# A shared expert computed beside the first attention unit's maxima, and loads moved to earlier stages

## The chip, the core and the metric

The kernel runs on one core of one Trainium2 chip. The metric is the device time of one execution in microseconds; several executions give a median. The engines are called PE (TensorE, with PEld for its weight loads), DVE (VectorE), ACT (ScalarE), POOL (GpSimd) and SP (SyncE, which here only issues DMAs). They run side by side, each through its own instructions in order, and wait for one another on semaphores.

## What is computed

Two layers, each with an attention-like branch `s` and a gating branch `g`. The change touches the gating branch of the first layer, a mixture of 32 experts with a shared expert `z` that every one of the 4096 tokens passes:

```python
xn = _layernorm(x, axis=-1)
s = _L0_attn_ref(xn, ...)
g = _silu(_L0_ffn_ref(xn, ...))
x = x + s * g
...
def _forward(x, wg, w1, w2, w3, sw1, sw2, sw3):
    ...
    y = jnp.zeros((N + 1, DIM), x.dtype).at[buf_tok].add(out.reshape(E * cap, DIM))[:N]
    z = jax.nn.silu(xf @ sw1) * (xf @ sw3) @ sw2
    return (y + z).reshape(shape)
```

All sizes here are 128 wide: `xf` is 4096 x 128, `sw1`, `sw3` and `sw2` are 128 x 128. The second layer is a state-space scan with a small routed network as its gate.

## The kernel before

Everything is laid out by hand for each engine; the order of the work is the order of the calls in the five engine programs, and what crosses between engines is a semaphore. Tokens are handled in NB = 8 blocks of 512. The stages, in time order:

1. The opening: load x, normalise (S0), transpose (XNT), the router's logits, the smoothed copy of x (XC, which lies in the memory of YM), queries and keys as three bf16 parts to DRAM, values, and on VectorE the choice of experts and the rows of their buffers (to L745, semaphore rows_done).
2. The attention over 32 units (a head of a batch). Each unit has 32 chunks of maxima: PE's `max_scores` (L1565) writes a chunk of 1024 scores into one of two buffers of two PSUM banks (banks 4 to 7), VectorE's `unit_max` (L751) reduces it. Then come 64 score matmuls (L1610), exponentials on ScalarE (L1184) and the weighing of values (L1583). PE starts with `max_chunk` for CHUNKS + AHEAD = 42 chunks (L1594), that is the first unit and ten chunks of the second, and only then starts the scores; from there the maxima of later units are dealt out between scores. GpSimd makes each unit's values and splits its maxima (`values`, `largest`), and from the 17th unit on scatters the tokens to the experts' buffers.
3. SP's queue around the start of the attention: the query and key stores, then `load_unit` for units 0 to 3 (12 DMAs each), then at L464 the store of XC to xct_d (2 MB, semaphore xct_st), the first maxima row, and the groups of units with their stores and loads.
4. The experts: 32 rounds on PE, ScalarE and VectorE (L1632 to L1665), with SP loading tokens and weights and storing each expert's output (L514).
5. The shared expert, eight blocks, in loops of two blocks per trip: PE multiplies XNT by two of the three weights in EW[0] (L1682, L1683), ScalarE takes the Silu of one product (L1229), VectorE multiplies it by the other (L797), PE projects (L1675), VectorE copies the result into YM (L790). Its weights are the 33rd load of expert weights. At the same time GpSimd begins to gather the experts' outputs for the tokens (L1473; 16 gathers a block, two blocks ahead of their use).
6. The tail of the first layer, eight blocks in a software pipeline written out without loops: `normalise` (L823), residual, normalisation, feed-forward, `combine` (L855, adds the gathered rows to YM), the gate, then the second layer's projections. Its loads are `load_attn` (L526 to L528); the second layer's constants (CONSTS1: win, wp, wo1, r1, io1, and alog, sc_aff) are loaded by SP after the first two blocks' loads. VectorE (L886) and PE (L1763) wait for all of these constants ahead of the tail.
7. The scan of the second layer and its output.

`after(eng, sem, count)` waits for a semaphore unless the count is not positive; `hold` is the same on SP. `repeat` writes a body out once and loops over the rest.

Of the kernel before, what the change touches and what calls it, by code (L numbers as in the profile page):

```python
# [113 lines left out]
def build(nc, a, out):  # L114
# [3 lines left out]
    with ExitStack() as ctx:  # L118
# [169 lines left out]
        x_ld = [sem(f"x_ld{i}") for i in range(NB // 2)]  # L288
# [50 lines left out]
        z_ld, fw_ld = [sem(f"z_ld{i}") for i in range(4)], sem("fw_ld")  # L339
# [10 lines left out]
        def aff1(i):  # L350
# [3 lines left out]
        mh_ready, sg_done, hh_done, mo_ready, ym_done, g_done, x1_done = (  # L354
            sem(n) for n in ("mh_ready", "sg_done", "hh_done", "mo_ready", "ym_done", "g_done", "x1_done"))
# [10 lines left out]
                                              wa[0].rearrange("p t c -> p (t c)"), wa[3].rearrange("p t c -> p (t c)"))]  # L366
        QPARTS, KPARTS = halves16[0:3], halves16[3:6]
# [33 lines left out]
        def _(sp):  # L401
# [6 lines left out]
            def load_x(i):  # L408
                half = slice(2 * TB * i, 2 * TB * (i + 1))
                sp.dma_start(X[:, half, :], x_v[:, half, :]).then_inc(x_ld[i], 16)  # L410
# [60 lines left out]
            def group(k, last=False, clear=False):  # L471
                for w in range(4):
# [35 lines left out]
            for e in range(E):  # L508
                refill_tokens(e + 6)
                if e + 4 <= E:  # L510
# [68 lines left out]
            def load_pair(s, i):  # L579
                k = GP * s + i  # L580
                sp.dma_start(XG[s % 2][i].rearrange("p (t c) -> p t c", t=2), xg[:, 2 * k:2 * k + 2, :]).then_inc(z_ld[i], 16)
                sp.dma_start(ZG[s % 2][i].rearrange("p (t c) -> p t c", t=2), zg[:, 2 * k:2 * k + 2, :]).then_inc(z_ld[i], 16)
# [32 lines left out]
            for s in range(1, GROUPS1):  # L615
                for i in range(GP):
                    hold(z_ld[i], 32 * s)
# [11 lines left out]
        def _(v):  # L629
# [4 lines left out]
            def stats_x(j):  # L634
                if j % 2 == 0:
                    v.wait_ge(x_ld[j // 2], 16)
# [149 lines left out]
            def shared_out(j, w):  # L786
                v.wait_ge(mo_ready, E + j + 1)
                if isinstance(j, int) and j == 0:
                    v.wait_ge(xct_st, 16)
                v.tensor_copy(YM[:, bass.ds(TB * j, TB), :], PS[:, 4 + w, :].rearrange("p (t d) -> p t d", d=D)).then_inc(ym_done, 1)  # L790

            def shared(k):
                for w in range(2):
                    j = 2 * k + w
                    v.wait_ge(sg_done, E + j + 1)
                    after(v, mo_ready, E + j - 1)
                    v.tensor_tensor(HH[w][:, :], SG[w][:, :], PS[:, 2 + w, :], ALU.mult).then_inc(hh_done, 1)  # L797
                    if not (w == 0 and isinstance(k, int)):
                        shared_out(j - 1, 1 - w)
            repeat(v, NB // 2, shared)  # L800
            shared_out(NB - 1, 1)


# [1220 lines left out]
```

## Time and profile before

| | us |
|---|---|
| median of three runs | 2232.33 (2227.75 to 2234.72) |
| the profiled execution | 2227.2 |
| its span, first to last instruction | 2224.3 |
| mean granted TensorE clock | 0.924 |

The profile is of one execution. Times are microseconds from the first instruction. A row of the timeline is start, duration, engine, line, operation, output <- inputs, shape and count, and in brackets how long the engine had idled and what released it. The chain of waits goes back from the last instruction, at each step to what released it.

### The profile page before, as it was taken

The numbers are of one execution on the slowest core, as the hardware profiler recorded it, in microseconds if no ns is written. First come the engines' busy times: TensorE is split into PE (matmuls) and PEld (weight loads), VectorE is DVE, ScalarE is ACT, GpSimd is POOL, SyncE is SP. The second block draws the span as 40 slices with busy tenths as digits, with TensorE's granted clock in tenths as the row PEclk, the third lists the DMA queues.
The fourth block names the chain that finished last, engine by engine and source line by source line (L and its number), as shares of the span: only waits on it lengthen the run. The fifth ranks groups of instructions, "written<-read, shape, count | busy, mean of one in ns | idle before, by whom it ended". The sixth has DMA issues, their size and how long they took to land.

```text
span 2224.3 us, 33537 instructions
## 1 busy us (share of the span) xinstructions
PE 1895.7 (85%) x11750; PEld 716.8 (32%) x11750; DVE 1791.1 (81%) x2721; ACT 1446.7 (65%) x2807; POOL 330.5 (15%) x507
## 2 busy tenths in 40 slices
PE   6537999999999999999999999889845666689894
PEld 4211222222222222222222222167623433356563
DVE  4999999999999999999999999133335767478778
ACT  4314888888888888888888888833212233467552
POOL 3000000000001222222222220000235532000000
PEclk9667999999999999999999999999967878789896
DMA  2131121210101111111111110157622232222221
GB/s 78 66 135 34 48 80 47 80 50 25 35 21 42 36 42 44 38 47 37 48 38 42 45 48 9 32 169 206 168 61 76 77 96 71 72 81 57 92 76 38
DMA packets 145702, 143.86 MB, mean 65 GB/s; under 512 B 29414, under 2 KB 124522, under 8 KB 145386
## 3 DMA queue, kind: packets, MB, share of 16 engines
q1 hardware_dynamic: 137194, 124.56, 18.5%
q0 software_dynamic: 8352, 17.29, 2.7%
q8 instruction: 89, 1.46, 0.3%
q14 instruction: 67, 0.55, 0.1%
HBM read 80.99 MB, written 60.03 MB: 63 GB/s over the span
## 4 chain that ended last, share of the span: by engine, by line
PE 68%; DVE 14%; ACT 8%; another core or an unknown queue 4%; issue 4%; DMA 1%; SPq 0%; ACTq 0%; DVEq 0%
PE PS L1583 22%; PE PS L1610 17%; PE PS L1565 8%; DVE mxp L751 5%; PE PS L1657 3%; ACT probs L1184 2%; ACT SG L1169 2%; PE PS L1713 2%; PE PS L1813 2%; PE PS L1831 1%; PE PS L1644 1%; PE PS L1722 1%; PE PS L1758 1%; PE PS L1834 1%
## 5 line engine op out<-in xcount | busy, mean ns | idle before, releaser
L751 DVE TENSOR_REDUCE mxp<-PS 128x1 f32<-128x1024 f32 x1024 | 1203.1, 1219 | 44.5 <-PE PS L1565 29.4
L1184 ACT ACTIVATE probs<-PS 128x512 f32<-128x512 f32 x2048 | 1061.7, 603 | 168.1 <-PE PS L1610 164.6
L1610 PE MATMUL PS<-stacks 51*128 51x512 bf16 x2048 | 615.6, 383 | 28.7 <-ACT probs L1184 16.8
L1565 PE MATMUL PS<-stacks 48*128 48x512 bf16 x2048 | 518.7, 393 | 49.1 <-DVE mxp L751 32.6
L1583 PE MATMUL PS<-probs,VH 128*32 128x512 f32 x4096 | 546.8, 606 | 6.8 <-ACT SG L1169 6.1
L1610 PEld LDWEIGHTS PS<-stacks 51*128 51x128 bf16 x2048 | 154.4, 94 | 682.0 <-ACT probs L1184 612.5
L1473 POOL DMA_INDIRECT VP<-oe_d,ROWI x128 | 132.0, 1031 | 331.0 <-issue 257.2
L1565 PEld LDWEIGHTS PS<-stacks 48*128 48x128 bf16 x2048 | 109.3, 94 | 216.5 <-DVE mxp L751 179.7
L1448 POOL DMA_INDIRECT xe_d<-xn_s,rows_s x128 | 125.4, 980 | 331.5 <-PE PS L1583 297.5
L764 DVE TENSOR_TENSOR stacks<-stacks,PS 128x640 f32<-128x640 f32 x32 | 26.2, 820 | 135.0 <-ACT stacks L1216 135.0
L1583 PEld LDWEIGHTS PS<-probs,VH 128*32 128x32 f32 x4096 | 81.6, 108 | 124.9 <-issue 109.2
L1427 POOL CAST spl<-nmx 128x16 bf16<-128x16 f32 x32 | 6.3, 198 | 566.5 <-DVE nmx L754 480.2
L1657 PE MATMUL PS<-stacks,ews 128*128 128x320 f32 x256 | 76.4, 441 | 5.9 <-DVE stacks L764 4.1
L1713 PE MATMUL PS<-wa,wff 128*128 128x512 f32 x64 | 43.6, 839 | 34.1 <-ACT wa L1239 18.8
L1758 PE MATMUL PS<-stacks,probs 128*128 128x512 f32 x64 | 41.5, 777 | 27.8 <-ACT SG L1277 18.2
L1216 ACT ACTIVATE stacks<-PS 128x640 f32<-128x640 f32 x32 | 22.5, 705 | 59.7 <-PE PS L1657 59.7
L1657 PEld LDWEIGHTS PS<-stacks,ews 128*128 128x128 f32 x256 | 46.0, 189 | 27.3 <-issue 9.0
L1435 POOL COPY VH<-VP 128x128 f32<-128x128 f32 x32 | 10.4, 328 | 277.7 <-PE PS L1583 201.9
L1173 ACT ACTIVATE mT<-PS 48x128 bf16<-48x128 bf16 x32 | 8.6, 268 | 66.1 <-PE PS L1571 66.1
L1644 PEld LDWEIGHTS PS<-ews,stacks 128*128 128x128 f32 x320 | 40.7, 192 | 6.5 <-DVE stacks L764 1.6
L1207 ACT ACTIVATE stacks<-PS 128x640 f32<-128x640 f32 x32 | 22.5, 704 | 30.5 <-PE PS L1636 30.4
L1644 PE MATMUL PS<-ews,stacks 128*128 128x128 f32 x320 | 41.0, 275 | 1.4 <-DVE stacks L770 1.4
(350 smaller groups left out, 1906.0 us busy)
## 6 DMA issues: line engine op xcount, KB each, us to landing
xe_d<-zt SPq DMA_DIRECT2D x16, 640.0 KB
stacks<-xe_d SPq DMA_DIRECT2D x32, 320.0 KB, 3.3
oe_d<-stacks SPq DMA_DIRECT2D x32, 320.0 KB, 2.4
o_d<-SG SPq DMA_DIRECT2D x256, 32.0 KB, 1.6
ews<-in_ew_dram SPq DMA_DIRECT2D x33, 192.0 KB, 2.4
stacks<-ql_d SPq DMA_DIRECT2D x64, 96.0 KB
stacks<-kl_d SPq DMA_DIRECT2D x64, 96.0 KB
probs<-xs_d SPq DMA_DIRECT2D x18, 256.0 KB, 4.0
```

Source lines behind the costliest of these rows:

```text
L751: v.tensor_reduce(mxp[:, n // 2, n % 2:n % 2 + 1], MXB[n % 2].rearrange("p a c -> p (a c)"), X_AX, ALU.max).then_inc(mx_done, 1)
L1169: act.activation(OE[half][:, :], OB, ACT.Copy).then_inc(o_evac, 1)
L1184: act.activation(probs[:, at:at + 512], PS[:, bank_of(u, e), :], ACT.Exp, scale=float(1.0 / np.sqrt(np.float32(DK)))).then_inc(exp_done, 1)
L1448: pool.indirect_dma_start(xe_d, bass.IndirectOffsetOnAxis(rows_s[i][:, n:n + 1], 0), xn_s[i][:, :], None, bounds_check=E * CAP - 1, oob_is ...
L1473: pool.indirect_dma_start(GB[:, t % (2 * TB), n, :], None, oe_d, bass.IndirectOffsetOnAxis(ROWI[:, t, n:n + 1], 0), bounds_check=E * CAP, ...
L1565: mm = pe.matmul(MXB[n % 2][:, i, :], QS[w][o:o + MAXROWS, (n // 2) * P:(n // 2 + 1) * P], KS[w][o:o + MAXROWS, key:key + 512], start=True ...
L1583: mm = pe.matmul(OB[32 * jg:32 * jg + 32, :], VH[w][:, kt, :], probs[:, at:at + 512], start=(kt < 2), stop=(kt >= TCH - 2))
L1610: pe.matmul(PS[:, bank_of(u, e), :], KS[w][o:o + KROWS + 3, kt * P:(kt + 1) * P], QS[w][o:o + KROWS + 3, q0:q0 + 512], start=True, stop=Tr ...
L1644: mm = pe.matmul(o, hhe[w % 2][:, t * P:(t + 1) * P], EW[w][:, 2, :], start=True, stop=True)
L1657: mm = pe.matmul(PS[:, 2 + 2 * m + h, 0:CAP // 2], EW[w][:, m, :], xeT[w % 2][:, h * CAP // 2:(h + 1) * CAP // 2], start=True, stop=True)
L1713: pe.matmul(PS[:, 2 + f % 2, :], wff1[:, f * P:(f + 1) * P], f_(wa[3]), start=True, stop=True).then_inc(f_ready, 1)
L1758: pe.matmul(PS[:, 5 - t % 2, :], PJ_T[:, cols(t)], win[:, 0:2 * DI], start=True, stop=True).then_inc(zx_ready, 1)
```

## The change

- The shared expert is computed in the opening of the attention. PE gets two functions that it calls between the first 42 chunks of maxima: `shared_in` (two matmuls into banks 0 and 2) behind chunks 1, 6, ... 36, `shared_project` (into bank 3) behind chunks 5, 10, ... 35, and once more behind the loop, where PE then waits for the last evacuation. The wait for rows_done moves from chunk 32 to chunk 1.
- ScalarE takes the Silu and copies the second product to SBUF, and copies the projection into YM. Ahead of this it waits for the stores of queries, keys and XC.
- GpSimd multiplies the two, behind `values` of the first three units; `largest(0)` stands between its sixth and seventh product.
- SP loads the shared weights in the opening, all of CONSTS1 but win ahead of the first group of units, and the first expert weights once the shared expert is through. Behind the experts the waits ahead of `load_attn` are new ones, and the wait for the experts' stores stands ahead of win.
- The old shared stage is gone from PE, ScalarE and VectorE. Two sets of load semaphores are merged to make room.

```diff
             load_x(0)
             sp.dma_start(ident[:, :], a["ident"]).then_inc(id_ld, 16)
             for i in range(1, NB // 2):
                 load_x(i)
+            load_weights(sp, E)
...
+            hold(c_ld, 16 * NCONST)
+            for dst, src in CONSTS1[1:]:
+                sp.dma_start(dst, a[src]).then_inc(c_ld, 16)
+            sp.dma_start(alog[:, 0:2, :], a["alog"].partition_broadcast(P)).then_inc(c_ld, 16)
+            sp.dma_start(sc_aff[:, :, :], a["sc_aff"].partition_broadcast(P)).then_inc(c_ld, 16)
             repeat(sp, GROUPS // 4, lambda k: group(k, clear=True))
             loop_only(sp, GROUPS // 4, GROUPS - 1, group)
+            hold(sh_projected, NB)
             for e in range(4):
                 load_weights(sp, e)
...
-                if e + 4 <= E:
+                if e + 4 < E:
                     hold(mo_ready, e + 1)
                     load_weights(sp, e + 4)
                 hold(oe_out, e + 1)
...
                 sp.dma_start(rl_d[:, j * 512:(j + 1) * 512], LS[0][G * j:G * j + G, :]).then_inc(rl_st, 16)
-            hold(oes_st[0], 16 * E // 2)
-            hold(oes_st[1], 16 * E // 2)
-            hold(rl_st, 16 * NB)
...
             hold(xct_st, 16)
+            hold(rl_st, 16 * NB)
+            hold(xt_ready, E)
             load_attn(0)
+            hold(hh_done, E)
             load_attn(1)
-            for dst, src in CONSTS1:
-                sp.dma_start(dst, a[src]).then_inc(c_ld, 16)
-            sp.dma_start(alog[:, 0:2, :], a["alog"].partition_broadcast(P)).then_inc(c_ld, 16)
-            sp.dma_start(sc_aff[:, :, :], a["sc_aff"].partition_broadcast(P)).then_inc(c_ld, 16)
+            hold(oes_st[0], 16 * E // 2)
+            hold(oes_st[1], 16 * E // 2)
+            sp.dma_start(win[:, :], a["win"]).then_inc(c_ld, 16)
...
+            act.wait_ge(ql_st, 48 * NB)
+            act.wait_ge(kl_st, 48 * NB)
+            act.wait_ge(xct_st, 16)
+            for j in range(NB + 1):
+                if j < NB:
+                    act.wait_ge(sh_ready, j + 1)
+                    after(act, sh_product, j - 1)
+                    act.activation(SHG[j % 2], PS[:, 0, :], ACT.Silu)
+                    act.activation(SHV[j % 2], PS[:, 2, :], ACT.Copy).then_inc(sh_gated, 1)
+                if j == NB - 1:
+                    write_rows(0, 1)
+                if j > 0:
+                    act.wait_ge(sh_projected, j)
+                    act.activation(YM[:, TB * (j - 1):TB * j, :], PS[:, 3, :].rearrange("p (t d) -> p t d", d=D), ACT.Copy).then_inc(sh_out, 1)
...
+            def product(j):
+                pool.wait_ge(sh_gated, j + 1)
+                after(pool, sh_projected, j - 1)
+                pool.tensor_tensor(HH[j % 2][:, :], SHG[j % 2], SHV[j % 2], ALU.mult).then_inc(sh_product, 1)
+
-            for u in range(UNITS // 2):
+            for u in range(3):
                 values(u)
-                if u >= 2:
-                    largest(u - 2)
+            for j in range(NB):
+                if j == NB - 2:
+                    largest(0)
+                product(j)
+            for u in range(3, UNITS // 2):
+                values(u)
+                largest(u - 2)
...
+            def shared_in(j):
+                after(pe, sh_gated, j)
+                for bank, n in ((0, 0), (2, 1)):
+                    mm = pe.matmul(PS[:, bank, :], EW[0][:, n, :], XNT[:, j * 512:(j + 1) * 512], start=True, stop=True)
+                mm.then_inc(sh_ready, 1)
+
+            def shared_project(j):
+                pe.wait_ge(sh_product, j + 1)
+                after(pe, sh_out, j)
+                for t in range(TB):
+                    mm = pe.matmul(PS[:, 3, t * P:(t + 1) * P], HH[j % 2][:, t * P:(t + 1) * P], EW[0][:, 2, :], start=True, stop=True)
+                mm.then_inc(sh_projected, 1)
+
+            pe.wait_ge(ew_ld[0], 16)
             for m in range(CHUNKS + AHEAD):
                 max_chunk(m)
-                if m == CHUNKS:
+                if m == 1:
                     pe.wait_ge(rows_done, 1)
                 if m == CHUNKS + 3:
                     turn_max(0, 1)
+                if m % 5 == 1 and m // 5 < NB:
+                    shared_in(m // 5)
+                if m % 5 == 0 and 0 < m // 5 < NB:
+                    shared_project(m // 5 - 1)
+            shared_project(NB - 1)
+            pe.wait_ge(sh_out, NB)
```

Removed with no other trace: the functions `shared`, `shared_out` and `shared_project` of the old stage on VectorE (L786 to L801), ScalarE (L1222 to L1230) and PE (L1669 to L1687), with their semaphore ym_done.

## Rows read from the trace of the kernel before

**Rows 1.** The page, busy time of each engine: us, share of the span, instructions.

```profile
PE 1895.7 (85%) x11750; PEld 716.8 (32%) x11750; DVE 1791.1 (81%) x2721; ACT 1446.7 (65%) x2807; POOL 330.5 (15%) x507
```

**Rows 2.** The timeline, start of the attention.

```profile
144.11 36.28 DVE L751 TENSOR_REDUCE mxp<-PS 128x1 f32<-128x1024 f32 x32
...
146.51 0.61 PE L1565 MATMUL PS<-stacks 48*128 48x512 bf16 x2 [0.52 <-DVE mxp L751]
...
183.93 0.27 ACT L1173 ACTIVATE mT<-PS 48x128 bf16<-48x128 bf16 x1 [66.14 <-PE PS L1571]
...
190.91 3.99 ACT L1184 ACTIVATE probs<-PS 128x512 f32<-128x512 f32 x7 [6.71 <-PE PS L1610]
```

**Rows 3.** Windows: length, busy PE, PEld, DVE, ACT, POOL; granted clock, DMA share, GB/s.

```profile
150.00:160.00 10.00, 5.38 (x18) 0.84 (x18) 10.00 (x10) 0.00 (x0) 0.00 (x0) 0.50 0.31 125
...
191.00:195.00 4.00, 4.00 (x15) 0.75 (x19) 4.00 (x4) 3.76 (x7) 0.00 (x0) 0.50 0.02 7
195.00:199.00 4.00, 4.00 (x24) 0.73 (x16) 2.31 (x3) 2.07 (x4) 0.00 (x0) 0.51 0.00 0
199.00:203.00 4.00, 3.94 (x28) 0.95 (x24) 3.45 (x4) 2.89 (x6) 0.00 (x0) 1.00 0.02 4
```

**Rows 4.** The timeline of VectorE, last expert copy and first tail instruction.

```profile
1590.75 0.28 DVE L770 COPY stacks<-PS 128x128 f32<-128x128 f32 x1
...
1645.08 0.68 DVE L823 TENSOR_TENSOR stacks<-stacks 128x512 f32<-128x512 f32 x1
```

**Rows 5.** The chain of waits in the shared expert, its three longest pieces.

```profile
1599.26 8.84 another core or an unknown queue
1608.25 26.55 another core or an unknown queue
1635.17 5.35 another core or an unknown queue
```

**Rows 6.** The timeline of POOL, first and last of the first 32 gathers.

```profile
1594.74 1.06 POOL L1473 DMA_INDIRECT VP<-oe_d,ROWI  x1 [194.88 <-issue]
...
1635.20 1.00 POOL L1473 DMA_INDIRECT VP<-oe_d,ROWI  x1 [0.31 <-issue]
```

**Rows 7.** The timeline of SP's queue behind the experts.

```profile
1591.46 3.85 SPq L518 DMA_DIRECT2D rl_d<-probs  x8
...
1596.71 1.32 SPq L526 DMA_DIRECT2D stacks<-o_d  x2
...
1602.42 0.50 SPq L547 DMA_DIRECT2D stacks<-in_win_dram  x1
```

**Rows 8.** Windows in the shared expert, columns as in rows 3.

```profile
1608.00:1612.00 4.00, 2.26 (x9) 2.21 (x10) 0.69 (x1) 0.60 (x1) 3.08 (x4) 0.57 0.97 303
1612.00:1616.00 4.00, 3.22 (x4) 0.67 (x2) 0.00 (x0) 0.00 (x0) 3.08 (x4) 0.57 0.22 62
```

**Rows 9.** The page, DMA issues: KB each, median us from issue to landing.

```profile
ews<-in_ew_dram SPq DMA_DIRECT2D x33, 192.0 KB, 2.4
```

**Rows 10.** The chain of waits from 1669 to 1870, shares of that stretch.

```profile
by line: another core or an unknown queue 28.9%; PE PS L1713 12.7%; issue 11.9%; PE PS L1722 7.1%; PE PS L1758 5.8%; ACT L1246 2.6%; ACT L1235 2.6%; DVE YM L855 2.3%; PE PS L1719 2.1%; PE PS L1718 1.9%; DVE wa L817 1.7%; ACT SG L1276 1.5%; 
```

**Rows 11.** Line 464: duration ns, first and last start; time to landing.

```profile
L464 SPq DMA_DIRECT2D xct_d<-YM x1: 361/361/361, 157.9 to 157.9; - x1
...
DMA to landing us min/median/max: 16.8/16.8/16.8
```

**Rows 12.** The chain of waits, matmuls of the shared expert at full clock.

```profile
1590.96 0.86 PE PS L1683 x2
...
1593.54 0.99 PE PS L1675 x8
```

**Rows 13.** The timeline of PE, the same matmuls at half clock.

```profile
1609.74 2.07 PE L1675 MATMUL PS<-ews,HH 128*128 128x128 f32 x8 [5.67 <-issue]
...
1611.60 1.92 PE L1682 MATMUL PS<-XNT,ews 128*128 x2
```

**Rows 14.** Line 1411: duration ns min/median/max, first and last start.

```profile
L1411 POOL COPY YM<-XNT x8: 602/608/610, 17.9 to 41.4; 64x512 f32<-64x512 f32 x8
```

More of the change, by code:

```diff
@@ L286, in build @@
         ones_set = sem("ones_set")
-        x_ld = [sem(f"x_ld{i}") for i in range(NB // 2)]
+        xz_ld = [sem(f"xz_ld{i}") for i in range(4)]
         var_ready, std_ready = sem("var_ready"), sem("std_ready")
@@ L338, in build @@
                              "g_st"))
-        z_ld, fw_ld = [sem(f"z_ld{i}") for i in range(4)], sem("fw_ld")
+        fw_ld = sem("fw_ld")
+        sh_ready, sh_gated, sh_product, sh_projected, sh_out = (
+            sem(n) for n in ("sh_ready", "sh_gated", "sh_product", "sh_projected", "sh_out"))
         yl_ready, pr_ready, s2_done = (
@@ L353, in build @@
         ew_ld = [sem(f"ew_ld{i}") for i in range(4)]
-        mh_ready, sg_done, hh_done, mo_ready, ym_done, g_done, x1_done = (
-            sem(n) for n in ("mh_ready", "sg_done", "hh_done", "mo_ready", "ym_done", "g_done", "x1_done"))
+        mh_ready, sg_done, hh_done, mo_ready, g_done, x1_done = (
+            sem(n) for n in ("mh_ready", "sg_done", "hh_done", "mo_ready", "g_done", "x1_done"))
         zero_st, staged = sem("zero_st"), sem("staged")
@@ L366, in build @@
                                               wa[0].rearrange("p t c -> p (t c)"), wa[3].rearrange("p t c -> p (t c)"))]
+        SHG = [t[:, :] for t in SG]
+        SHV = [wa[1 + 3 * i].rearrange("p t c -> p (t c)") for i in range(2)]
         QPARTS, KPARTS = halves16[0:3], halves16[3:6]
@@ L409, in load_x @@
                 half = slice(2 * TB * i, 2 * TB * (i + 1))
-                sp.dma_start(X[:, half, :], x_v[:, half, :]).then_inc(x_ld[i], 16)
+                sp.dma_start(X[:, half, :], x_v[:, half, :]).then_inc(xz_ld[i], 16)
             load_x(0)
@@ L616, in _ @@
                 for i in range(GP):
-                    hold(z_ld[i], 32 * s)
+                    hold(xz_ld[i], 32 * s + 16)
                     if s >= 2:
@@ L635, in stats_x @@
                 if j % 2 == 0:
-                    v.wait_ge(x_ld[j // 2], 16)
+                    v.wait_ge(xz_ld[j // 2], 16)
                 for t in range(TB):
@@ L783, in _ @@
             expert_out(E - 1, 3, E // 2 - 1)
[L786 to L801, printed above, removed]
             def stats(src, groups, bn, agg):
@@ L851, in combine @@
                 v.wait_ge(ga_ld[j % 2], 64 * TB * (j // 2 + 1))
-                v.wait_ge(ym_done, NB)
+                v.wait_ge(sh_out, NB)
                 for n in range(KTOP):
@@ L1223, in _ @@
                 act.wait_ge(oe_st[half], 64 * UNITS)
-            def shared(k):
-                for w in range(2):
-                    act.wait_ge(mh_ready, E + 2 * k + w + 1)
-                    act.wait_ge(hh_done, E + 2 * k + w - 1)
-                    act.activation(SG[w][:, :], PS[:, w, :], ACT.Silu).then_inc(sg_done, 1)
-            repeat(act, NB // 2, shared)
             def root(what, agg, groups):
@@ L1652, in experts @@
                     pe.wait_ge(xt_out, e + 1)
-                    pe.wait_ge(ew_ld[w], 16 * (k + 1))
+                    pe.wait_ge(ew_ld[w], 16 * (k + (1 if w else 2)))
                     after(pe, hh_done, e)
@@ L1668, in _ @@
             pe.wait_ge(hh_done, E)
-            pe.wait_ge(ew_ld[0], 16 * (E // 4) + 16)
-            def shared_project(j, w):
-                pe.wait_ge(hh_done, E + j + 1)
-                after(pe, ym_done, j - 1)
-                for t in range(TB):
-                    mm = pe.matmul(PS[:, 4 + w, t * P:(t + 1) * P], HH[w][:, t * P:(t + 1) * P], EW[0][:, 2, :], start=True, stop=True)
-                mm.then_inc(mo_ready, 1)
-            def shared(k):
-                for w in range(2):
-                    j = 2 * k + w
-                    pe.wait_ge(hh_done, E + j - 1)
-                    pe.matmul(PS[:, w, :], EW[0][:, 0, :], XNT[:, bass.ds(j * 512, 512)], start=True, stop=True)
-                    pe.matmul(PS[:, 2 + w, :], EW[0][:, 1, :], XNT[:, bass.ds(j * 512, 512)], start=True, stop=True).then_inc(mh_ready, 1)
-                    if not (w == 0 and isinstance(k, int)):
-                        shared_project(j - 1, 1 - w)
-            repeat(pe, NB // 2, shared)
-            shared_project(NB - 1, 1)
+            pe.wait_ge(oe_out, E)
             cols = lambda t: slice(t * P, (t + 1) * P)
```

10 lines of the change are left out of this document (4 added, 6 removed).

## The prediction

> **What bounds the kernel now.** I read the page first: PE is busy for 85% of the span and VectorE (DVE) for 81% [rows 1], most of it in the attention, which the change leaves as it is. It touches the attention's two edges, so I read both from the timeline and the chain of waits.
>
> At the front edge, VectorE reduces the maxima of the first attention unit, 32 reductions from 144.11, 36.28 us in all, so 1.13 us each. PE needs 0.61 us for a chunk and idles 0.52 us until VectorE frees a buffer; ScalarE (ACT) has idled 66.14 us at 183.93. The first exponential starts at 190.91, and from there 32 units follow one another without a gap, so a delay of that start moves all that follows [rows 2]. While PE waits like this its granted clock is 0.50, the 1.2 GHz level; it is at 1.00, 2.4 GHz, only from 199 on, after 8 us of unbroken work [rows 3].
>
> At the rear edge, VectorE's last expert copy ends at 1591.03 and the first tail instruction, L823, starts at 1645.08 [rows 4]. The shared expert fills these 54.05 us, but little of it is work: the chain has three waits on an unknown queue there, 8.84, 26.55 and 5.35 us, 40.7 in all [rows 5]. Beside them GpSimd (POOL) issues its first 32 gathers, from 1594.74 to 1636.20, one every 1.3 us, and the stalls end when they do [rows 6].
>
> **The rear edge: what it gives.** The three parts there vanish: matmuls, products, copies, and the loops that hold them. The 54 us don't all come back, since the tail has waits of its own. SP is one queue in order. The loads of the tail's first two blocks stay behind the last expert's store, the sum of weights and eight stores of L518, so the first, L526, is still issued at 1596.71, and win still behind both blocks at 1602.42 [rows 7]; the new waits on xt_ready, hh_done and the expert stores are already met by then. VectorE and PE wait for win before their first tail instruction. The DMA engines are full until 1612 [rows 8]. What leaves this queue is wp, wo1, sc_aff and smaller ones, some 0.5 MB, which at the 303 GB/s of these rows is 2 us. So the tail can start at about 1610 instead of 1645, 35 us earlier. Bounds: 1606 at the earliest (a 192 KB load lands in 2.4 us [rows 9], so the 322 KB of win in 4.0 if nothing is ahead of it), 1636 at the latest, if the gathers stall the tail as they stalled the shared expert.
>
> Between 1610 and 1636 it runs beside gathers. The tail of before does that from 1669 to 1870, 201 us with 96 gathers (125 us at 1.3 each). Of the chain there, 28.9% is an unknown queue and 11.9% "issue", together 82 us, or 0.65 us per us of gathers [rows 10]. So 26 us of gathers take 17, and I credit 35 - 17 = **18 us**, with 9 and 39 as ends.
>
> Here a rule weighs on the sum. The stalls of the chain are in straight code too [rows 10], at 0.65 against 40.7 of 41.5 us in the loops [rows 5, 6]. The Trainium skill, "Runtime: NRT & Kernel Launch", section "Instruction fetch mechanics", says that instructions are streamed ahead in order and that a taken branch breaks this and forces a fetch. By that rule the stalls would belong to the loops, go with them, and the rear edge would give 35 us; I take the row, and keep the other as a rival.
>
> **The front edge: what it costs.** The eight blocks of the shared expert are dealt into PE's loop over 42 chunks: two matmuls behind chunks 1, 6, ... 36, a projection behind 5, 10, ... 35, the eighth behind the loop, then a wait for the last evacuation. ScalarE's part of it begins with a wait for the store of XC, since YM is the same memory. That store is SP's L464, behind all loads of the first four units. It is issued at 157.89 and takes 16.8 us to land [rows 11], so ScalarE can't start before 174.7. PE, in order, stands at the projection of block 0 behind chunk 5, reached at about 151, and all later chunks stand behind it; VectorE starves too.
>
> Prices. A shared matmul of 512 columns takes 0.86 us at full clock, so a pair 1.7, and a projection 1.0 [rows 12]; at half clock 1.9 for one, 3.6 for a pair, whose ends overlap by 0.2, and 2.1 [rows 13]. ScalarE takes 0.6 us for each of two evacuations of 512 columns, as its exponentials do (seven in 3.99 us [rows 2]). GpSimd's product of two 128x512 tiles isn't in the trace. Its nearest row is the 64x512 copy with one input, 0.61 us [rows 14]; that is the low end, 2.4 (twice for the inputs, twice for the partitions) the high one, and I take 1.2, two passes of the copy. The Trainium skill, "GPSIMD Engine Reference", section 3.1, gives 4497 ns for 2048 elements of this operation, a quarter of which is an estimate of 1.1 us; the sum would be the same.
>
> Then, on the time axis of before: 174.7 + 1.2 (ScalarE) + 1.2 (GpSimd) = 177.1; the projection at half clock, as PE has idled, 179.2; chunk 6, 179.8; the matmuls of block 1, 183.4. Six rounds follow, each of five chunks, a projection and a pair. In a round at full clock VectorE's five reductions take 5.65 us and PE's 1.0 + 0.3 + 1.7 + 0.3 in a row are nearly covered by the two buffered chunks: followed chunk by chunk, 5.9 us. At half clock PE's row is 2.1 + 0.6 + 3.6 + 0.6 and the round 9.8. After the last pair: five chunks at VectorE's pace, the last projection, its evacuation 0.6 and the first score, 6.5 us together.
>
> The clock decides between 5.9 and 9.8. PE's 0.54 busy share from 150 to 160 stayed at 0.50 [rows 3]; a half-clock round is some 86% busy, between that and the 100% of 191 to 199 that raised it. I take two rounds at half and four at full, 43.2 us, so the first exponential comes at 183.4 + 43.2 + 6.5 = 233.1, **42 us** later than 190.91. All rounds at full give 34, all at half about 61; the product's ends move this by 1 us, or by 6 at the high end if every full round waits for it. So 33 to 62.
>
> Edits at about nothing: the wait for rows_done moved to chunk 1 ends at 144.2, where VectorE starts on the maxima anyway; weights and constants loaded earlier are one load in the opening, covered by the row of transposes before the logits, and six issues of SP behind L464, when its next duty is a store after 20 us of attention; GpSimd's unit copies wait behind the products, but unit 3 needs its values three units later; two shorter waits at the expert weights are met long before. What covers them is slack of tens of microseconds; if it fails, a few microseconds at the front.
>
> **Sum.** 42 - 18 = +24 us. The profiled execution took 2227.2 us around a span of 2224.3; its sum is 2251. The median of the three runs is 2232.3, 5 us higher, and I put the sum on it: **2256 us**, slower by 1.1%. About 0.3%, 6.7 us, is what a measurement of this kernel can tell from no change.
>
> **Rivals.** *Free tail*: the stalls are the loops' own, the tail runs unhindered from 1610, and the rear edge gives 35 us: +7, 2239 us. For it: every stall in the shared expert lies in a loop [rows 5]. Against it: straight code stalls as well [rows 10]. Chance 0.18.
>
> *Cold front*: PE stays at half clock through all rounds, since VectorE's pace keeps interrupting it, +61 - 18 = +43, 2275 us. For it: the clock of 0.50 all through 150 to 160 with the same waits; against it: more PE work per round. Chance 0.17.
>
> *Closed gap*, the other side: the tail's first blocks are indeed loaded in the experts, so that L823 follows the last expert copy at once and PE's residual begins at 1591; the 54 us come back whole, and 42 - 54 = -12, 2220 us. It decides once L823 starts within 5 us of the last copy. Against it: SP reaches L526 only after the last expert's store and L518, and nothing in the diff moves it ahead of them. That is also where the change would not do what it says, and my forecast already assumes it doesn't. Chance 0.10.
>
> **Numbers.** The forecast has 0.55. Front 33 to 62 and rear 9 to 39 reach from -6 to +53 us; I take -4 to +52, 2228 to 2284 us, which holds forecast, cold front and free tail but for their outer ends, and leaves out the closed gap. Faster by over 0.3% is the closed gap, 0.10. Within 0.3%, 2226 to 2239, is the lower half of the free tail and the low end of the forecast, 0.14. The rest, 0.76, is slower.
>
> **What would show it.** In the profile after: ScalarE's first shared Silu at about 175, on the heels of L464's landing; a hole of some 25 us in VectorE's L751 from chunk 6 on; rounds of 6 to 10 us with the clock rising in them; the first exponential near 233; units as long as before; L823 about 19 us after the last expert copy, or stalls on an unknown queue soon behind it, until the first 32 gathers are out. I am wrong if the maxima run on without a hole (then the store of XC wasn't what ScalarE waited for), if GpSimd's product takes over 2.4 us, or if the tail's first block passes its gathers without a stall.

## The result and the profile after

The changed kernel takes 2259.5 us (median of 10 runs, 2252.5 to 2290.7) against 2233.0 for the kernel before on the same chip (10 runs): a ratio of 1.0115, 95% interval 1.0094 to 1.0136. It is slower by some 26 us, where 2256 us and slower was predicted. The profiled execution of the changed kernel is one of its longer ones, 2273.7 us around a span of 2271.9; what sets it apart from the median is named below. The ratios here and below leave out executions more than 1.5% above the fastest of their kernel, here the one of 2290.7 us.

The timeline of the changed kernel at the front edge, where rows 2 and 11 stood before (L469 stores XC, L1197 is the shared Silu, L1451 the product, L1611 the projection, L760 the maxima, L1175 the exponentials):

```profile
158.04 0.36 SPq L469 DMA_DIRECT2D xct_d<-YM  x1
...
174.83 1.28 ACT L1197 ACT_TABLE_LOAD   x1 [57.26 <-DMA xct_d<-YM]
176.13 0.60 ACT L1197 ACTIVATE SG<-PS 128x512 f32<-128x512 f32 x1
...
177.30 1.26 POOL L1451 TENSOR_TENSOR HH<-SG,wa 128x512 f32<-128x512 f32 x1 [58.22 <-ACT wa L1198]
...
178.61 2.07 PE L1611 MATMUL PS<-ews,HH 128*128 128x128 f32 x8 [27.77 <-POOL HH L1451]
...
181.26 1.23 DVE L760 TENSOR_REDUCE mxp<-PS 128x1 f32<-128x1024 f32 x1 [28.62 <-PE PS L1572]
...
236.33 1.28 ACT L1175 ACT_TABLE_LOAD   x1
...
237.62 3.54 ACT L1175 ACTIVATE probs<-PS 128x512 f32<-128x512 f32 x7
```

ScalarE begins 0.1 us from where it was forecast, and what released it, in brackets, is the landing of that one store. It begins with a table load of 1.28 us, which the forecast didn't have, so the Silu itself starts at 176.13. VectorE's 28.62 us of idling is the price of the wait, paid once. Then come the rounds. The PE starts of five chunks' first pair lie at 184.87, 192.94, 199.43, 205.92, 215.55, 223.65 and 230.22, so they take 6.5 to 9.6 us. The windows over them show the granted clock going up and down (columns as in rows 3):

```profile
180.00:190.00 10.00, 8.15 (x28) 3.62 (x26) 5.84 (x5) 1.57 (x3) 1.26 (x1) 0.67 0.00 0
190.00:200.00 10.00, 8.15 (x32) 3.19 (x30) 7.11 (x7) 2.04 (x4) 1.27 (x1) 0.91 0.00 0
200.00:210.00 10.00, 6.30 (x31) 2.95 (x30) 9.26 (x9) 2.68 (x6) 2.53 (x2) 0.94 0.00 0
210.00:220.00 10.00, 8.15 (x28) 3.94 (x28) 6.18 (x6) 1.57 (x3) 1.27 (x1) 0.67 0.00 0
```

The first exponential comes at 237.62 against 190.91 [rows 2], 46.7 us later.

The rear edge in the timeline, answering to rows 4, 6 and 7 (L779 is the last expert copy, L529 and L533 to L558 SP's queue, L1480 the gathers, L814 the tail's first block):

```profile
1657.41 0.28 DVE L779 COPY stacks<-PS 128x128 f32<-128x128 f32 x1
1658.12 3.76 SPq L529 DMA_DIRECT2D rl_d<-probs  x8
...
1661.39 1.06 POOL L1480 DMA_INDIRECT VP<-oe_d,ROWI  x1 [216.25 <-DMA oe_d<-stacks]
...
1663.18 1.32 SPq L533 DMA_DIRECT2D stacks<-o_d  x2
...
1669.55 0.46 SPq L558 DMA_DIRECT2D stacks<-in_win_dram  x1
...
1677.35 0.69 DVE L814 TENSOR_TENSOR stacks<-stacks 128x512 f32<-128x512 f32 x1 [19.66 <-issue]
```

The tail begins 19.66 us behind the last copy, not 54.05, so 34.4 us are gained there. The chain of waits shows what follows. Its longest piece comes 7 us into the tail, and more come behind it, three of them shown:

```profile
1684.66 17.28 issue
...
1733.60 6.77 issue
...
1745.36 5.45 another core or an unknown queue
...
1826.82 8.91 another core or an unknown queue
```

From the first tail block to the end it is 594.5 us, against 579.2 before, so 15.3 are given back, and the rear edge nets 19.1.

The last expert copy is 66.7 us later than before, 20 more than the first exponential. The windows of the last attention unit say why: there this execution ran at the lower of the two clock levels, 0.50 (1.2 GHz), for some 60 us:

```profile
1460.00:1480.00 20.00, 18.44 (x67) 2.25 (x63) 0.00 (x0) 10.96 (x22) 0.00 (x0) 0.50 0.22 66
1480.00:1500.00 20.00, 18.66 (x69) 2.46 (x69) 0.00 (x0) 12.25 (x24) 0.00 (x0) 0.50 0.03 7
```

In spans: +46.7 at the front, +20.0 in the last unit, -34.4 and +15.3 at the rear make +47.6, which is 2271.9 less 2224.3.

### The profile page after: what moved, and what is told of

Its sections match the earlier page's. It is cut to its first block, busy times and chain, and to the rows that moved or that the text cites. A ratio compares the mean times of both kernels' runs of the same rounds, so it can differ in the third digit from the quotient of the medians.

```text
span 2271.9 us, 33487 instructions
## 1 busy us (share of the span) xinstructions
PE 1916.3 (84%) x11750; PEld 719.7 (32%) x11750; DVE 1781.9 (78%) x2705; ACT 1456.8 (64%) x2825; POOL 340.5 (15%) x515
## 4 chain that ended last, share of the span: by engine, by line
PE 69%; DVE 12%; ACT 7%; issue 5%; DMA 2%; another core or an unknown queue 2%; SPq 2%; POOL 0%; DVEq 0%; ACTq 0%
PE PS L1590 22%; PE PS L1638 17%; PE PS L1572 8%; DVE mxp L760 4%; PE PS L1685 3%; ACT probs L1175 2%; ACT SG L1160 2%; PE PS L1822 1%; PE PS L1840 1%; PE PS L1723 1%; PE PS L1672 1%; PE PS L1732 1%; PE PS L1768 1%; PE PS L1604 1%
## 5 line engine op out<-in xcount | busy, mean ns | idle before, releaser
L760 DVE TENSOR_REDUCE mxp<-PS 128x1 f32<-128x1024 f32 x1024 | 1204.2, 1219 | 88.9 <-PE PS L1572 73.9
L1175 ACT ACTIVATE probs<-PS 128x512 f32<-128x512 f32 x2048 | 1061.1, 603 | 179.8 <-PE PS L1638 176.5
L1638 PE MATMUL PS<-stacks 51*128 51x512 bf16 x2048 | 624.9, 389 | 27.0 <-ACT probs L1175 14.5
L1590 PE MATMUL PS<-probs,VH 128*32 128x512 f32 x4096 | 560.2, 619 | 6.6 <-ACT SG L1160 5.9
L1572 PE MATMUL PS<-stacks 48*128 48x512 bf16 x2048 | 509.9, 386 | 38.1 <-DVE mxp L760 21.3
L1480 POOL DMA_INDIRECT VP<-oe_d,ROWI x128 | 131.9, 1030 | 339.3 <-DMA oe_d<-stacks 216.2
L1220 ACT ACTIVATE stacks<-PS 128x640 f32<-128x640 f32 x32 | 22.5, 705 | 62.1 <-PE PS L1685 62.1
L1707 PE MATMUL PS<-brow,ones 1*128 1x512 f32 x16 | 11.6, 802 | 45.8 <-issue 23.2
L1273 ACT ACTIVATE SG<-PS 128x256 f32<-128x256 f32 x32 | 12.3, 383 | 50.9 <-remote 28.1
L1672 PEld LDWEIGHTS PS<-ews,stacks 128*128 128x128 f32 x320 | 40.7, 192 | 6.5 <-DVE stacks L773 1.6
```

The source lines that it names most:

```text
L760: v.tensor_reduce(mxp[:, n // 2, n % 2:n % 2 + 1], MXB[n % 2].rearrange("p a c -> p (a c)"), X_AX, ALU.max).then_inc(mx_done, 1)
L1175: act.activation(probs[:, at:at + 512], PS[:, bank_of(u, e), :], ACT.Exp, scale=float(1.0 / np.sqrt(np.float32(DK)))).then_inc(exp_done, 1)
L1480: pool.indirect_dma_start(GB[:, t % (2 * TB), n, :], None, oe_d, bass.IndirectOffsetOnAxis(ROWI[:, t, n:n + 1], 0), bounds_check=E * CAP, ...
L1572: mm = pe.matmul(MXB[n % 2][:, i, :], QS[w][o:o + MAXROWS, (n // 2) * P:(n // 2 + 1) * P], KS[w][o:o + MAXROWS, key:key + 512], start=True ...
L1590: mm = pe.matmul(OB[32 * jg:32 * jg + 32, :], VH[w][:, kt, :], probs[:, at:at + 512], start=(kt < 2), stop=(kt >= TCH - 2))
L1638: pe.matmul(PS[:, bank_of(u, e), :], KS[w][o:o + KROWS + 3, kt * P:(kt + 1) * P], QS[w][o:o + KROWS + 3, q0:q0 + 512], start=True, stop=Tr ...
```

## The experiments

Eleven runs. Every ratio is to the kernel before on the same chip, with its 95% interval.

**The changed kernel again.** To see whether the last unit's fall of the clock belongs to the change. No edit.

> The changed kernel once more, unchanged, for a second profile. Theory (the fall of the granted clock to 0.50 in the last attention unit, with its 20 us, belongs to that one execution): here the last unit runs at 1.00 as in the kernel before, the last expert copy comes near 1637 us instead of 1657.7, and the time is near 2255 us; the hole of 28 us in the maxima is there all the same, first exp near 237. Rival (the fall belongs to the change): the last unit runs at 0.50 again and the time is near 2270 us.

Measured: 2250.9 us (two runs), ratio 1.0110 (1.0069 to 1.0152). The profiled span is 2246.4 us. The first exponential is at 237.01, the last copy ends at 1634.08, and the clock in the last unit is 1.00:

```profile
1460.00:1480.00 20.00, 16.19 (x104) 3.58 (x101) 0.00 (x0) 17.62 (x35) 0.00 (x0) 1.00 0.24 71
```

So the changed kernel doesn't always show the fall. That it has nothing to do with the change isn't shown: 3 of its 12 executions on record took 2270 us and more, at mean granted clocks of 0.901 to 0.915, and of the kernels below 2 of 10 with the early store and 4 of 10 with the first of the earlier tails lie 13 us and more above the rest, at 0.905 to 0.913. None of the 61 of the kernel before took more than 2241.4. Where the clock fell in the executions without a profile isn't known.

Without the fall the spans add up as follows: the last copy is 43.1 us later than before (46.1 at the first exponential, less 3.0 by which the attention was shorter), the tail's start 19.56 us behind it gains 34.5, and the stretch after it is 13.6 longer. That is +22.1, the difference of the spans. This profile comes from a chip on which the kernel before has a median of 2226.4, against 2233.0 in the first comparison, so the ratio is the safer figure.

**The store of XC ahead of q and k.** If ScalarE waits for that store, it need only be issued sooner.

```diff
+hold(h_out, TCH // TB)
+hold(xc_ready, NB)
+sp.dma_start(xct_d, XC).then_inc(xct_st, 16)
 for j in range(NB):    # stores of q and k
...
-hold(h_out, TCH // TB)  # behind the loads of four units
-hold(xc_ready, NB)
-sp.dma_start(xct_d, XC).then_inc(xct_st, 16)
 load_max(0, 0)
```

> The store of XC is issued ahead of the stores of q and k instead of behind them. Theory (the hole in the maxima is ScalarE's wait for that store): ScalarE's Silu begins as soon as the stores of q and k have landed and the first projection chunk is through, the 28.6 us hole of VectorE's L760 shrinks to under 6 us, the first exp starts near 208 us instead of 237.6, and the whole is about 29 us shorter than the changed kernel: some 2230 us, a ratio to the kernel before of 0.999. Rival (the hole comes from the stores of q and k or from the order on ScalarE): the hole stays over 20 us and the time stays within 5 us of the changed kernel's 2259. Second rival (the stores of q and k, now behind it, come later by what the store of XC takes and delay the maxima): the maxima start 5 to 15 us later and half of the gain is lost.

Measured: 2236.7 us, ratio 1.0031 (0.9995 to 1.0067). ScalarE and VectorE in its timeline:

```profile
146.51 1.28 ACT L1197 ACT_TABLE_LOAD   x1 [30.35 <-PE PS L1604]
...
152.94 1.23 DVE L760 TENSOR_REDUCE mxp<-PS 128x1 f32<-128x1024 f32 x1 [1.33 <-PE PS L1572]
...
211.97 3.53 ACT L1175 ACTIVATE probs<-PS 128x512 f32<-128x512 f32 x7
```

Silu now waits for PE's matmul alone, the hole is gone, and the exponentials start 25.7 us sooner, 4 us behind the theory's 208. Both rivals fall: the hole didn't stay, and the maxima start no later than before (142.48). Of the front's 46.7 us, 25.7 were this one wait, and 21.0 are the rounds with ScalarE's two table loads. The whole gains less than the front, 19 us by the ratios, and ends 7 us above the theory's 2230: from the last expert copy to the end this profile has 624.1 us, the two of the changed kernel 614.2 and 612.3, with the same code there. What makes that difference no run here shows.

**The whole shared expert ahead of the maxima**, on top of that: in banks 4 to 7, in the stretch in which PE waits for the loads of q and k.

```diff
+for j in range(NB):
+    shared_in(j)               # gate in bank 4 or 7, value in bank 5
+    if j > 0:
+        shared_project(j - 1)  # bank 6
+shared_project(NB - 1)
 for m in range(CHUNKS + AHEAD):
+    if m == 1:
+        pe.wait_ge(sh_out, NB)
     max_chunk(m)
     ...
-    if m % 5 == 1 and m // 5 < NB:
-        shared_in(m // 5)
-    if m % 5 == 0 and 0 < m // 5 < NB:
-        shared_project(m // 5 - 1)
```

The wait for rows_done goes back behind chunk 32, and ScalarE and GpSimd finish with the shared expert before they turn to the first unit's maxima.

> With the store of XC early, the whole shared expert is computed ahead of the maxima, in banks 4 to 7, in the stretch from about 121 to 142 us in which TensorE waits for the first unit's q and k and VectorE for nothing that the maxima need. Theory (the front cost that is left, 21 us, is TensorE's and ScalarE's work put between the chunks of the maxima): eight rounds of about 3.3 us from 121.5 to 148, first maxima some 5 us later than before, first exp near 196 instead of 212 us, the whole near 2237 - 16 = 2221 us, ratio 0.994. Rival (the clock falls to its lower level in this stretch, rounds of 5.5 us): the shared expert ends near 166 and the whole stays within 4 us of 2237.

Measured: 2219.5 us, ratio 0.9960 (0.9940 to 0.9979), faster than both kernels. Two of its windows (columns as in rows 3), then its timeline:

```profile
128.00:133.00 5.00, 4.96 (x24) 3.04 (x24) 4.83 (x6) 3.26 (x6) 2.21 (x2) 1.00 0.24 75
...
153.00:160.00 7.00, 3.79 (x14) 0.73 (x14) 7.00 (x8) 0.00 (x0) 0.00 (x0) 0.50 0.16 65
```

```profile
146.15 10.26 DVE L760 TENSOR_REDUCE mxp<-PS 128x1 f32<-128x1024 f32 x9
...
192.95 3.99 ACT L1175 ACTIVATE probs<-PS 128x512 f32<-128x512 f32 x7 [5.42 <-PE PS L1636]
```

PE goes into this stretch at full clock and, now kept busy, stays there; a round takes about 2.7 us and the eight are over at 146. The maxima then run at 0.50 and lose nothing, since VectorE sets their pace (7.00 of 7.00 us busy). Of the 21 us, 19 are gone: most of the price was that of the place between the chunks, not of the work.

Two things bound this. The stretch isn't free for VectorE, which is still at the rows of the experts' buffers there: with GpSimd's products beside it this takes 26.3 us (119.97 to 146.23), against 22.6 with the early store alone. One instruction of it in the timeline, here and then with the early store alone:

```profile
124.36 2.04 DVE L737 TENSOR_TENSOR probs<-probs 128x896 f32<-128x896 f32 x1
...
124.40 1.09 DVE L737 TENSOR_TENSOR probs<-probs 128x896 f32<-128x896 f32 x1
```

And the clock doesn't always hold. The last kernel of this section has the same front; in its profile PE waited 2.28 us for ScalarE in the first round and then fell to 0.50 for a while, the eight rounds ended 5 us later, and the first exponential came at 198.01, so that 14 of the 21 us were gone:

```profile
128.00:133.00 5.00, 4.89 (x12) 3.22 (x13) 4.83 (x6) 1.30 (x3) 1.59 (x2) 0.50 0.24 84
```

**The product by VectorE**, with the early store, straight from PSUM behind one maximum in five, without ScalarE's copy and GpSimd.

```diff
-act.activation(SHG[j % 2], PS[:, 0, :], ACT.Silu)
-act.activation(SHV[j % 2], PS[:, 2, :], ACT.Copy).then_inc(sh_gated, 1)
+act.activation(SHG[j % 2], PS[:, 0, :], ACT.Silu).then_inc(sh_gated, 1)
...
+v.tensor_tensor(HH[j % 2][:, :], SHG[j % 2], PS[:, 2, :], ALU.mult).then_inc(sh_product, 1)
...
-after(pe, sh_gated, j)    # in shared_in: the banks are free once the product has read them
+after(pe, sh_product, j)
```

> With the store of XC early, the product of the shared expert is VectorE's, straight from the accumulators behind one chunk's maximum in five, in place of GpSimd's with ScalarE's copy ahead of it. Theory (VectorE with 5 maxima of 1.23 us is nearly the bound of a round of 6.5 us at full clock): 0.69 us more for it in each of eight rounds, less what idle time it fills: first exp 0 to 5 us later, the whole 2237 to 2242 us. Rival (the chain through ScalarE's copy and GpSimd's 1.26 us sets the round): rounds some 1.2 us shorter, first exp near 202, the whole near 2227 us.

Measured: 2255.7 us, ratio 1.0113 (1.0085 to 1.0142). Neither theory priced it: by the ratios some 18 us more than with GpSimd, and 17.0 at the first exponential (228.93). PE's timeline shows rounds of 10.2 us, all alike, and a window of ten us the mean clock:

```profile
185.39 3.74 PE L1600 MATMUL PS<-XNT,ews 128*128 128x512 f32 x4
...
195.59 3.76 PE L1600 MATMUL PS<-XNT,ews 128*128 128x512 f32 x4
```

```profile
180.00:190.00 10.00, 7.75 (x22) 3.38 (x22) 6.24 (x7) 0.88 (x3) 0.00 (x0) 0.66 0.00 0
```

Each pair runs at half clock here, and no round at 6.5 us appears. That is what the prediction feared for all rounds. With GpSimd's product some rounds run at half clock too, in 9.6 us, so only some 0.6 of the 10.2 is the product's place itself. Why the clock doesn't rise for whole rounds with the product there is not settled.

**The rear without the shared expert.** The changed kernel; it leaves out the shared expert's projections, Silu, products and its part of the output.

```diff
-v.wait_ge(sh_out, NB)
+v.wait_ge(xct_st, 16)
...
-if m % 5 == 1 and m // 5 < NB:
-    shared_in(m // 5)
-if m % 5 == 0 and 0 < m // 5 < NB:
-    shared_project(m // 5 - 1)
```

> Leaves out the shared expert altogether (its two projections, the Silu, the products, its part of the output); all the loads that the change moved stay moved. It shows the rear part of the change alone. Theory (rear gains 18: 35 from the tail's earlier start, less 17 of stalls beside the gathers): first exp near 189 us, the tail's first VectorE block about 19 us after the last expert copy, and the whole about 2233 - 18 = 2215 us, ratio 0.992. Free tail (the stalls beside the gathers do not grow): 2233 - 35 = 2198 us, ratio 0.984. Closed gap (the tail starts right behind the last copy): 2233 - 54 = 2179 us, ratio 0.976.

Measured: 2212.4 us, ratio 0.9897 (0.9880 to 0.9913), so 19 to 27 us shorter than before. The first exponential comes at 189.53, the tail's first block 19.96 us behind the last copy. The free tail (0.984) and the closed gap (0.976) are outside the interval, and so, by a hair, is the theory (0.992): by the ratio it gains 23 us and not 18. The profile gives less; from the last copy to the end it has 623.1 us against 633.3 before, 10.2 us.

**The rear loads alone.** The kernel before with the loads moved and the shared expert left behind the experts.

```diff
-hold(oes_st[0], 16 * E // 2)
-hold(oes_st[1], 16 * E // 2)
-hold(rl_st, 16 * NB)
...
 hold(xct_st, 16)
+hold(rl_st, 16 * NB)
+hold(xt_ready, E)
 load_attn(0)
+hold(hh_done, E)
 load_attn(1)
...
```

The constants move as in the next experiment, the input weights stand behind the waits for the experts' stores.

> The kernel before with the rear of the change alone: constants in attention, the tail's first blocks loaded in the experts, the input weights last; the shared expert stays behind the experts. Theory (in the kernel before the gap of 54 us is the shared expert stalled beside the first gathers, not the loads): the tail's first block still starts about 50 us after the last expert copy and the whole is within 5 us of 2234. Rival (the late loads made the gap): it shrinks to under 35 us and the whole is 10 to 20 us shorter, so that the shared expert need not have moved.

Measured: 2233.5 us, ratio 0.9998 (0.9979 to 1.0017). The tail's first block comes 55.8 us behind the last copy, and the chain has its long waits ahead of it as before:

```profile
1605.87 17.57 another core or an unknown queue
...
1623.81 17.15 another core or an unknown queue
```

```profile
1647.03 0.68 DVE L826 TENSOR_TENSOR stacks<-stacks 128x512 f32<-128x512 f32 x1
```

With the shared expert in the gap, the loads are worth nothing.

**The constants alone** (loaded in attention, the input weights where they were).

```diff
+for dst, src in CONSTS1[1:]:   # alog and sc_aff too
+    sp.dma_start(dst, a[src]).then_inc(c_ld, 16)
 repeat(sp, GROUPS // 4, lambda k: group(k, clear=True))
```

> The kernel before with only one part of the change: the second layer's constants are loaded during attention, the input weights of the second layer stay where they were, as the last load ahead of the tail. Theory (nothing waits for these constants in the gap behind the experts; the tail's start is set by the first attention blocks): within 3 us of the kernel before, 2230 to 2236 us. Rival (the constants' loads stood in the way of the tail's first blocks): the tail starts 5 to 15 us earlier and the whole is 2218 to 2228 us.

Measured: 2233.2 us, ratio 0.9999 (0.9985 to 1.0012). Nothing, as costed.

**Without the gathers, and with half of them.** The stalls at the rear are laid on the gathers; these take them away.

```diff
-v.wait_ge(ga_ld[j % 2], 64 * TB * (j // 2 + 1))
+v.wait_ge(ga_ld[j % 2], 32 * TB * (j // 2 + 1))   # half; none: no wait
...
-for n in range(KTOP):
+for n in range(KTOP // 2):                        # half; none: no loop
...
```

> The changed kernel without the 128 gathers of the experts' rows and without the wait for them; leaves the experts' outputs out of the sum. Theory (the tail's stalls on unknown queues and on issue are paid for the gathers, at 0.65 us for each us of them): the stalls of 5 to 17 us in the chain between 1655 and 1960 us go, the tail from its first VectorE block to the end falls from 594 us by some 70 to 100 us, and the whole is near 2259 - 85 = 2174 us, ratio 0.974. Rival (the stalls come from elsewhere, as code not yet fetched or the queue of SyncE): they stay, and the whole changes by less than 20 us.

> The changed kernel with two of the four gathers of each block of tokens left out (64 of 128; the outputs of the third and fourth choice are not those of the experts). Theory (each gather has its price in stalls, 76 us for 128, so 0.6 us each): the whole is near 2259 - 38 = 2221 us. Rival (the stalls are a price paid once, at the tail's first passage through its code): 2245 us or more. Second rival (the price falls where the gathers' queue runs longest, so that the last ones cost most): 2200 us or less.

Measured: without them 2183.2 us, ratio 0.9765 (0.9748 to 0.9781); with half of them 2196.1, ratio 0.9857 (0.9825 to 0.9890). Against the changed kernel's 1.0115 the 128 gathers cost 3.5% or 78 us, and taking away half of them gives 58 of these back. The profiles give somewhat less: from the last expert copy to the end 612.3 and 614.2 us in the changed kernel, 560.3 with half of the gathers and 547.8 without, so 65 us for all, 12.5 of them for the half that was left. From the tail's first block to the end it is 63 to 65, under the theory's 70 to 100, and the whole is 9 us above its 2174. The chain over the tail, first of the changed kernel (from 1655 to 1960), then without gathers (from 1655 to 1942):

```profile
by line: issue 16.4%; another core or an unknown queue 15.6%; PE PS L1723 10.3%; PE PS L1732 7.1%; PE PS L1768 4.8%; DVE YM L846 3.0%; DMA stacks<-xct_d 2.3%; PE PS L1728 2.2%; PE PS L1709 2.2%; ACT L1232 2.1%; PE PS L1729 2.1%; PE PS L1707
```

```profile
by line: PE PS L1716 11.9%; PE PS L1725 7.5%; DMA xs_d<-SG 6.2%; PE PS L1761 5.0%; ACT L1231 3.6%; DVE wa L808 3.2%; PE PS L1702 3.2%; PE PS L1752 3.1%; DVE YM L845 3.1%; PE PS L1746 3.1%; PE PS L1815 3.1%; PE PS L1700 3.0%; issue 2.7%; PE 
```

"Issue" falls from 16.4% to 2.7%, and the unknown queue from 15.6% to no place in the list ahead of that, while the code and its loops are the same. The rival, code or SP's queue, would have left them: the stalls belong to the gathers. By what way the gathers hold up the other engines no run here shows. The price isn't even, either. Half of the gathers cost 20 us and the other half 58, so the theory (2221) and the price paid once (2245) missed and the second rival's time (2200 us or less) came; why one half costs so much more than the other isn't shown.

**An earlier tail.** With the early store, first all of the tail's first loads ahead of the last expert's store; then, with the shared expert ahead of the maxima too, only the first block.

```diff
 for e in range(E):
...
+    if e == 8:
+        hold(at_sum, 1)        # and the eight stores of rl_d
+    if e == E - 1:
+        hold(xt_ready, E)
+        load_attn(0)           # first version: load_attn(1) and win here too
     hold(oe_out, e + 1)        # ahead of the expert's store
```

> With the store of XC early, the stores of the row sums and the loads of the tail's first two blocks and of its input weights are issued before the last expert's output store instead of behind it. Theory (the 19.7 us from the last expert copy to the tail's first block are the queue of those DMAs, and stalls beside the gathers give back 0.65 us for each): the block starts 5 to 8 us behind the last copy, 12 to 14 us earlier, of which about 8 are given back: 2237 - 5 = 2232 us. Rival (nothing is given back): 2224 us. Second rival (what is gained turns into the same stalls in full): 2237 us.

> The shared expert ahead of the maxima as in the run that ended at 2219 us, and the rear mended once more: row sums stored during the experts, the first of the tail's blocks loaded ahead of the last expert's store, the second block and the input weights right behind that store, so that the gathers are not held up. Theory (the gathers cost a fixed price of some 75 us wherever they run beside other work, so that an earlier tail gains what it starts earlier as long as the gathers don't start later): the tail's first block some 10 us behind the last copy instead of 18.6, the gathers where they were, the whole near 2219 - 6 = 2213 us, ratio 0.992. Rival (the tail's start gains nothing, since the stalls beside the gathers take it all): 2217 to 2221 us.

Measured, the first: 2237.6 us, ratio 1.0046 (1.0013 to 1.0078). The tail's first block is only 10.37 us behind the last copy, 9 sooner, but the first gather 12.2 us behind it instead of 3.4, since the last store had to wait, and nothing is won: the time is the second rival's, the theory's 2232 missed. The second: 2208.8 us, ratio 0.9921 (0.9895 to 0.9947), the fastest of those that leave nothing out, 1.9% under the changed kernel's ratio. Its tail in the timeline:

```profile
1597.11 0.28 DVE L782 COPY stacks<-PS 128x128 f32<-128x128 f32 x1
...
1605.17 1.06 POOL L1481 DMA_INDIRECT VP<-oe_d,ROWI  x1 [198.59 <-DMA oe_d<-stacks]
...
1608.34 0.69 DVE L817 TENSOR_TENSOR stacks<-stacks 128x512 f32<-128x512 f32 x1 [10.95 <-DMA stacks<-in_win_dram]
```

The block starts where it was expected, but the gathers are some 4 us later than expected. Its interval and that of the 2219 us version meet at their ends and come from different chips, so what this last step adds is likely but not settled. The ratio is the theory's 0.992, though its condition, that the gathers start no later, wasn't met.

## Why the prediction was right, and where it was off

**The sign and the size.** +24 us was predicted, 22.1 shows between the spans of an execution without the fall of the clock, 26.5 between the medians. That it comes so near is in part luck: the front cost more than forecast, the rear gave a little more, and the rear's size moves by more than that from profile to profile. *Cold front* (2275), *free tail* (2239) and *closed gap* (2220) did not come; the profiled execution reached 2273.7, but by the last attention unit's clock and not by a cold front.

**The store of XC** was the right wait: a hole of 28.6 us against some 25, gone when the store is issued sooner.

**The product** took 1.26 us against 1.2. The Trainium skill's "GPSIMD Engine Reference", section 3.1, gives its 4497 ns for an addition of two inputs of 2048 elements; the estimate of 1.1 us worked out from it is within 0.2 of the trace.

**The rounds** took 45.35 us against 43.2. Two at half clock and four at full were forecast; measured were one of 9.6, two near 8.1 and three of 6.5. A round at full clock was put at 5.9 and took 6.5. What came before the rounds took 1.5 us more and what came behind them 0.9 more, 7.4 against 6.5. The sum left out two rows there: ScalarE loads a table for 1.28 us when it turns to the Silu, right behind its wait, and again when it goes on to the exponentials. So the front's term was 42 and measured 46.7 (46.1 in the second profile), a miss of 4 to 5 us in size, inside its bounds. The price of all rounds at half clock, 61, doesn't follow from the terms shown: six rounds of 9.8 give 58.

**The rear** was 18 and measured 19.1 and 20.9 in the changed kernel's two profiles against the one of the kernel before. Other profiles say how firm this is. From the last expert copy to the end, six with all gathers and the new code behind the experts have 612.3 to 626.4 us, the three with the old code 633.3 to 644.8; the means differ by 18.7, single pairs by 7 to 32. The start of the tail (19 us predicted, 19.66) was right. The stalls beside the gathers (17 predicted) gave back 15.3 and 13.6 in the changed kernel, but 24 to 29 in the other four of the six, against the same profile of before. That the shared expert's stalls end with its first 32 gathers was read too closely: the last of them ends at 1640.5 [rows 5], the gathers at 1636.2.

The rule weighed there, of the Trainium skill's "Runtime: NRT & Kernel Launch", section "Instruction fetch mechanics", speaks of taken branches whose target lies outside the 2-page window at hand. By it the stalls would have gone with the loops; they showed in the tail's straight code instead (17.28 us at 1684.66) and go with the gathers.

**What the prediction did not have.** It read the rear gain as an earlier start less a rate of stalls. Another reading fits more of the runs. From the first gather to the end, the three kernels with the shared expert behind the experts take 629.6 (before), 636.8 and 640.7 us; the eight others with all 128 gathers take 609 to 623, whether the tail starts 10 or 20 us behind the last copy. By this reading the gathers' price is much the same whatever runs beside them, and the gain is about the work taken out of that stretch, here the shared expert's (54.05 less 40.7 us of stalls is 13 us). It is argued from these sums and not shown: the eight differ among themselves by as much as that gain.

## What to carry to other kernels

Before work is dealt into a loop, look at what its first instruction waits for: here a buffer shared with a store that stood last in a long queue cost more than all the added work. What work costs depends on its place as much as on its amount: the same eight rounds cost 21 us between chunks on which another engine's pace depended, and 2 us in one profile and 7 in another in a stretch in which their engine waited for loads anyway. Moving work away from slow transfers may gain little more than that work, if something else takes its place beside them: here 34 us of an earlier start were worth about 19. And a gain of some 20 us needs more than one profile on each side, when stretches of the same code differ by 14.

## What the runs showed of the hardware

The granted clock made the largest surprises. TensorE entered the stretch before the maxima at 1.00 in the kernel with the early store alone and in the one with the shared expert moved there. Left idle there for most of the time, it was at 0.50 from 128 to 148 us; given the shared expert, it was at 1.00 up to 148, and in a second profile of the same front at 0.50 from 128 to 133 and back at 1.00 from 138. The first of these in its first window:

```profile
128.00:133.00 5.00, 0.00 (x0) 0.00 (x0) 4.86 (x5) 0.00 (x0) 0.00 (x0) 0.50 0.24 88
```

An instruction moved between engines off TensorE shifted the clock as well: with the product by VectorE the mean was 0.66 in every window of 10 us from 150 to 220, with GpSimd's, and the early store in both, it moved between 0.66 and 0.86 from 160 to 200. One execution of unchanged code held 0.50 for some 60 us that ran at 1.00 in another, 20 us of difference.

VectorE's instructions ran longer where GpSimd's products ran beside them: one on two inputs of 128x896 took 2.04 us, and 1.09 without.
